# Six accumulator banks and two transpose banks instead of four and four

### What is the reference?

```python
xn = _layernorm(x, axis=-1)
# branch 1
s = silu(einsum('bsh,ih->bsi', xn, w_gate))
_, idx = top_k(-abs(s), I // 2)        # the smaller half
s = s with s[row, idx] = 0
s = s * einsum('bsh,ih->bsi', xn, w_up)
b1 = einsum('bsi,hi->bsh', s, w_down)
# branch 2
base = einsum('bsd,od->bso', xn, W_base) + b_base
h = einsum('nd,erd->ner', xn, A_w)     # 8 experts, rank 16
moe = einsum('ner,ne,eor->no', h, w, B_w) * 2.0
x = x + b1 + base + moe
```

### Which lines change?

The eight PSUM banks are divided anew: six instead of four for accumulators, two instead of four for transposes. In the up and the down projection the accumulators are taken in turn from the six, by the running number g = 4 * window + m, and the matmul that opens accumulator g waits until number g - 6 has been emptied (before: the same m of the window before, which is g - 4). Gate, routing and base projections go on using the first four banks. All transposes now alternate between two banks.

```diff
-        quad = [en(nc.psum_tensor(f"q{i}", [128, 512], F32)) for i in range(4)]
-        pt16 = [en(nc.psum_tensor(f"pt{i}", [128, 128], F16)) for i in range(4)]
-        NPTB = 4
+        quad = [en(nc.psum_tensor(f"q{i}", [128, 512], F32)) for i in range(6)]
+        pt16 = [en(nc.psum_tensor(f"pt{i}", [128, 128], F16)) for i in range(2)]
+        NPTB = 2
...
+                                g = wi * NT + m
+                                bk = quad[g % 6]
                                 if k == 0:
-                                    if wi > 0:
-                                        tensor.wait_ge(vPC, n_vPC(c, wi - 1, m))
+                                    if g >= 6:
+                                        tensor.wait_ge(vPC,
+                                                       c * (NW * NT) + g - 5)
                                     else:
-                                        tensor.wait_ge(aFE,
-                                                       n_aFE(c, NWV - 1, m))
+                                        if g < NT:
+                                            tensor.wait_ge(aFE,
+                                                           n_aFE(c, NWV - 1, g))
+                                        elif c > 0:
+                                            tensor.wait_ge(vEP, c * (NWV * NT))
                                 mm = mark(tensor.matmul(
-                                    quad[m][:, 0:wl],
+                                    bk[:, 0:wl],
...
+                                g = hw * NT + m
+                                bk = quad[g % 6]
                                 if k == 0:
                                     tensor.wait_ge(
                                         aPT,
                                         c * NPT + 128 + NT + (m + 1) * IT)
-                                    if hw > 0:
-                                        tensor.wait_ge(vEP, n_vEP(c, hw - 1, m))
+                                    if g >= 6:
+                                        tensor.wait_ge(vEP,
+                                                       c * (NWV * NT) + g - 5)
+                                    else:
+                                        tensor.wait_ge(
+                                            vPC, c * (NW * NT) + NW * NT)
...
                                 mm = mark(tensor.matmul(
-                                    quad[m][:, 0:512], lhs,
+                                    bk[:, 0:512], lhs,
...
                         dc(vector.tensor_tensor(
                             out=S[:, m * I + w:m * I + w + wl],
                             in0=S[:, m * I + w:m * I + w + wl],
-                            in1=quad[m][:, 0:wl], op=OP.mult), vPC)
+                            in1=quad[g % 6][:, 0:wl], op=OP.mult), vPC)
...
                         n = di(vector.tensor_tensor(
-                            out=out32[p], in0=quad[m][:, 0:512],
+                            out=out32[p], in0=quad[(hw * NT + m) % 6][:, 0:512],
```

### Where does the old version spend its time?

How to read it: one execution, slowest core, us unless ns; L and a number is a source line. 1 busy time by engine, 2 the same in 40 slices (tenths; PEclk the granted TensorE clock), 3 DMA queues, 4 the chain that set the end, 5 groups by cost and what they waited for, 6 DMA issues and landing times.

```text
span 5888.9 us, 51349 instructions; the slowest of 8 cores (5870.5 to 5888.9 us)
## 1 busy us (share of the span) xinstructions
PE 4404.3 (75%) x20408; PEld 1988.5 (34%) x20408; DVE 1320.0 (22%) x1928; ACT 1215.5 (21%) x1522; POOL 548.1 (9%) x640
## 2 busy tenths in 40 slices
PE   5999867500499999797859999674005999998978
PEld 2444423200144454343324444232002444543433
DVE  2000053688400000000020000537884000000000
ACT  2000143666300030000010001436663000400000
POOL 0111101000011101110101111010000111010100
PEclk9999988755799988898969999887557999898989
DMA  6999967500499968999959999685005999699998
GB/s 125 147 145 147 127 89 121 88 0 0 66 144 145 144 94 134 158 145 151 151 125 147 145 147 130 87 127 81 0 0 74 145 144 143 86 143 151 152 151 142
DMA packets 669369, 683.02 MB, mean 116 GB/s; under 512 B 31184, under 2 KB 651728, under 8 KB 668112
## 3 DMA queue, kind: packets, MB, share of 16 engines
q0 software_dynamic: 631120, 612.61, 74.6%
q1 hardware_dynamic: 38016, 67.13, 3.6%
HBM read 1267.07 MB, written 25.17 MB: 219 GB/s over the span
## 4 chain that ended last, share of the span: by engine, by line
PE 69%; ACT 11%; DVE 8%; DMA 7%; issue 4%; SPq 1%; DVEq 0%; ACTq 0%; POOL 0%; POOLq 0%
PE q L507 21%; PE q L370 20%; PE q L470 19%; ACT sc L592 10%; PE q L428 7%; DMA xs<-x 3%; DMA wst<-wbT 2%; PE pt L486 2%; DVE S L815 1%; DVE st L757 1%; DMA ovr<-x 1%; DVE lns L653 1%; ACT S L541 0%; DMA ffn_scr<-ffst 0%; DVE ovr L829 0%
## 5 line engine op out<-in xcount | busy, mean ns | idle before, releaser
L470 PE MATMUL q<-wst,xT 128*128 128x512 f16 (+1 forms) x5632 | 1223.3, 376 | 899.7 <-DVE S L815 880.7
L507 PE MATMUL q<-wst,S 128*128 128x512 f16 x4128 | 1151.8, 387 | 184.1 <-DVE ovr L834 184.1
L370 PE MATMUL q<-wst,xT 128*128 128x512 f16 (+1 forms) x5632 | 1219.0, 375 | 24.0 <-ACT S L541 9.4
L470 PEld LDWEIGHTS q<-wst,xT 128*128 128x128 f16 x5632 | 549.2, 98 | 1574.2 <-issue 964.8
L592 ACT ACTIVATE sc<-ovr,st 128x6400 f16<-128x6400 f16 x144 | 810.6, 5629 | 256.1 <-DVE st L794 216.6
L370 PEld LDWEIGHTS q<-wst,xT 128*128 128x128 f16 x5632 | 548.3, 98 | 694.5 <-issue 83.1
L769 DVE TENSOR_SCALAR_CACHE_REDUCE sc<-ovr,st 128x4608 f16<-128x4608 f16 x144 | 721.7, 5012 | 65.5 <-ACT sc L592 47.9
L507 PEld LDWEIGHTS q<-wst,S 128*128 128x128 f16 x4128 | 410.7, 99 | 701.9 <-issue 236.1
L428 PE MATMUL q<-wst,xT 128*128 128x512 f16 x2048 | 482.3, 401 | 147.5 <-DMA wst<-wbT 143.0
L507 PE MATMUL q<-wst,sc 128*128 128x512 f16 x1376 | 532.7, 387 | 20.5 <-DVE ovr L834 15.2
L829 DVE TENSOR_TENSOR ovr<-q,ffst 128x512 f32<-128x512 f32 x64 | 44.2, 690 | 1500.3 <-PE q L507 1347.2
(11 more groups left out here) (79 smaller groups left out, 1206.4 us busy)
## 6 DMA issues: line engine op xcount, KB each, us to landing
wst<-wgT POOLq DMA_DIRECT2D x168, 1024.0 KB, 10.7
wst<-wuT POOLq DMA_DIRECT2D x168, 1024.0 KB, 11.0
wst<-wdT POOLq DMA_DIRECT2D x160, 1024.0 KB, 11.6
wst<-wbT POOLq DMA_DIRECT2D x64, 1024.0 KB, 11.5
ovr<-x SPq DMA_DIRECT2D x8, 2048.0 KB, 8.4
xs<-x SPq DMA_DIRECT2D x64, 256.0 KB, 5.6
y<-ovr SPq DMA_DIRECT2D x64, 256.0 KB, 5.3
wst<-wdT POOLq DMA_DIRECT2D x16, 768.0 KB, 9.9
```

The lines of the kernel that those rows point to most:

```text
L370: mm = mark(tensor.matmul(quad[m][:, 0:wl], xT[:, k * 512 + m * 128: k * 512 + (m + 1) * 128], wst[:, slot * SLOTB + kk * wl: slot * SLOTB ...
L470: mm = mark(tensor.matmul(quad[m][:, 0:wl], xT[:, k * 512 + m * 128: k * 512 + (m + 1) * 128], wst[:, slot * SLOTB + kk * wl: slot * SLOTB ...
L507: mm = mark(tensor.matmul(quad[m][:, 0:512], lhs, wst[:, slot * SLOTB + kk * 512: slot * SLOTB + (kk + 1) * 512], start=(k == 0), stop=(k ...
```

### How long did it take before?

| what | before |
|---|---|
| median of 2 runs | 5891.65 us |
| the profiled execution's own time | 5890.52 us |
| its span, slowest core | 5888.9 us |
| granted TensorE clock, mean | 0.866 |
| TensorE busy | 4404.3 us, 75% of the span |
| L470 up matmuls: busy, idle before them | 1223.3 us, 899.7 us (880.7 us until L815 on VectorE) |
| L507 down matmuls: busy, idle before them | 1151.8 + 532.7 us, 184.1 + 20.5 us (most until L834 on VectorE) |
| L486 transposes of S | 688 of them |
| software DMA queue (the weights) | 612.61 MB, 74.6% of 16 engines' span |
| DMA share and rate, up stage of the first chunk (1560 to 2140 us) | 1.01, 142 GB/s |

### Faster or slower?

The edit hardly moved the run time (+0.31%).

| what | before | after |
|---|---|---|
| ratio after to before | 1 | 1.0031, 95% interval 1.0018 to 1.0043 |
| span of the profiled execution, slowest core | 5888.9 us | 5909.1 us |
| its granted TensorE clock | 0.866 | 0.866 |
| on that core, idle ahead of the down matmuls, until VectorE / until weights | 199.3 us / 5.2 us | 15.6 us / 82.2 us |
| on that core, idle ahead of the transposes of S, until ScalarE | 2.7 us | 117.5 us |

1.0031 of 5891.65 us is about 5910 us, against 5785 us predicted.

The account below looks back on a forecast made before the run. TensorE, busy 75% of the span, was taken to set the time. Minus 200 (down), minus 52 (up), plus 114 and 10 (transposes) gave minus 128 us; some 20 given back made 5785 us, 5735 to 5865 in 8 of 10 cases.

Parts of the forecast that it names:

- minus 200 us in the down projection: Down projection, 14 window borders of 14.3 us each: 11.6 us less waiting plus some 2.7 us of slow matmuls, minus 200 us.
- minus 52 us in the up projection: Up projection, 42 borders: of 1.6 us lost per window about 0.4 us left, with two VectorE products ahead instead of four.
- plus 124 us for transposes on two banks: Transposes of S plus 114 us, entirely exposed between up and down, and the layer norm's transposes plus 10 us.
- about 20 us given back to the DMAs: Weights stream without pauses, with residual traffic on top and the DMA share near full: some 20 us given back, a guess.
- Transposes of S: Between up and down: two banks allow one transpose per 0.36 us against 0.19; 688 times 0.17 us, plus 114 us.
- The layer norm's transposes: Layer norm: its transposes on two banks mostly hide behind the next load, plus 10 us.
- the border: Down projection, between windows: the fourth matmul needs only the second epilogue, starting at 2300.16 instead of 2311.75, 11.6 us less.
- the 38 us that were to come from matmuls no longer running slowly behind a pause: Down projection: matmuls after each border's pause take 0.59 us against 0.38, some 2.7 us more per border, 14 borders.
- The strongest way to the other side: DMA cannot exceed its present rate, both gains vanish, transposes leave about 6015 us; chance of over 2% slower 0.04.

### Why was the prediction wrong?

It forecast 5785 us from four terms: minus 200 us in the down projection, minus 52 us in the up projection, plus 124 us for transposes on two banks, and about 20 us given back to the DMAs. The kernel took 1.0031 of the time before, about 5910 us. (Two sums are slightly off as written: 688 times 0.17 us is 117, not 114, and 42 times 1.2 us is 50, not 52.)

On one core, followed through both traces, the last matmul came 24 us later instead of 108 us earlier. Of these 132 us, 75 are lost gain in the down projection beyond the 20 us given back, 31 stand in the stage of routing, which the prediction put at nothing, 17 in the transposes of S, 7 in the up projection and 2 in the layer norm.

**The main cause.** Two transpose banks cost more than six accumulators gain. On that core the transposes of S grew by 131 us, the stage of routing, base projection and selection by 31 us and the layer norm by 12 us, 174 us in all; up and down shrank by 45 and 105 us, 150 us. (On the mean of the eight cores: 166 us lost, 155 us gained.) With the six accumulators kept and four transpose buffers restored (the two spare accumulators lent to the transposes) the kernel took 0.9755 of the time before, interval 0.9727 to 0.9783, and the transposes of S fell from 134 back to 68 us a chunk.

**Up: right.** Two of VectorE's products instead of four stand ahead of the next window's fourth matmul, as forecast: windows every 28.03 us instead of 29.23, minus 45 us against 52 forecast.

**Transposes of S: right in kind, 17 us too small (131 us against 114).** The round trip of 0.72 us, from the loading of a bank to its next loading behind ScalarE's copy, was read from the first transposes of a series, while the granted clock was still high. Then the clock stands at 0.50 (1.2 GHz of the two levels), in both kernels, where TensorE does nothing but small transposes, and a pair on two banks takes 0.77 us. It stood there too where the transposes did not wait: in the kernel before TensorE was busy 54 of 55 us. The windows view of the kernel after, for a stretch at the start of these transposes and one further in, and last of the kernel before (the stretch and its length in us; busy us and count of PE, PEld, DVE, ACT, POOL; granted clock; DMA share; GB/s):

```profile
2147.70:2151.00 3.30, 1.98 (x10) 0.91 (x10) 0.70 (x3) 1.90 (x9) 0.00 (x0) 0.85 1.11 166
2156.00:2280.00 124.00, 69.02 (x320) 33.60 (x320) 0.00 (x0) 69.41 (x321) 0.00 (x0) 0.50 0.00 1
...
2160.00:2215.00 55.00, 53.97 (x282) 29.41 (x281) 0.00 (x0) 54.01 (x282) 0.00 (x0) 0.50 0.01 1
```

Half of 0.77 is 0.38 us a transpose; minus 0.19 us, times 688, gives the 131 us. The layer norm's transposes cost 12 us against 10 forecast.

**Routing transposes: left out, 31 us on that core and 24 us on the mean of the eight.** There are only eight in the kernel, and the prediction passed over them. But they are emptied by ScalarE copies that stand behind the first bisection passes. With four banks no transpose has to wait for a copy; with two, the third and fourth wait a pass or more each, and the base projection starts about 30 us late. That the late start reaches the end of the stage is shown by giving these eight alone four buffers: the kernel took 0.9990 of the time before instead of 1.0031, and the stage took 833 and 828 us in the two chunks on the mean of the eight cores, instead of 844 and 841; in the kernel before it took 833 and 829.

**Down: the border was right, what follows it was not; 95 us of the gain are missing.** At the border between two windows TensorE waits about a microsecond for VectorE, as forecast (15.6 us in all instead of 199.3: 184 us saved where 162 were forecast). The failed step is the guess that the DMAs take back 20 us: TensorE's waits for weights alone rose from 7 to 82 us. With them failed the 38 us that were to come from matmuls no longer running slowly behind a pause: the busy time of the down matmuls stayed at 1683 us. The new pauses brought slow matmuls of their own: in a stretch of 3.1 us behind one of 2.60 us the granted clock was 0.51, where it had been 1.00 ahead of the pause, and three matmuls took 1.48 us instead of 0.81. The 75 and the 38 us, less the 22 us saved beyond the forecast, are most of the 95.

Before, the long pause let the residual reads and stores run while no weights were consumed. The DMAs then had time left: in the 40 us from a border on (GB/s in slices of 1 us) they moved up to 385 GB/s and then stood still for some 8 us.

```profile
GB/s 164 154 182 205 222 335 385 287 252 269 257 219 219 246 307 315 290 239 87 6 0 0 0 0 0 0 0 11 135 158 88 79 148 195 173 166 193 135 88 166
```

Now they run beside weights needed at full pace. The DMA view of the kernel after, for the 40 us from a border on and for the next 40 us (GB/s in 40 equal slices; queues with packets, MB, share of 16 engines; issues with count, KB each, median us to landing):

```profile
GB/s 113 151 157 152 120 155 242 236 228 195 204 220 215 194 261 237 211 179 147 142 138 182 255 231 238 292 260 243 215 161 180 196 177 161 121 154 167 125 181 205
DMA packets 6672, 7.64 MB, mean 191 GB/s; under 512 B 260, under 2 KB 5646, under 8 KB 6670
...
q0 software_dynamic: 4942, 4.99, 88.2%
q1 hardware_dynamic: 1728, 2.62, 22.6%
...
wst<-wdT POOLq DMA_DIRECT2D x5, 1024.0 KB, 14.6
```

```profile
DMA packets 5669, 5.74 MB, mean 143 GB/s; under 512 B 96, under 2 KB 5667, under 8 KB 5667
...
q0 software_dynamic: 5667, 5.71, 102.8%
...
wst<-wdT POOLq DMA_DIRECT2D x4, 1024.0 KB, 10.6
```

With 2.62 MB of residual traffic, 4.99 MB of weights land in 40 us, 125 GB/s, and a piece takes 14.6 us. A piece of 8 steps is consumed in 6.9 us (32 matmuls of 0.216 us) and asked for two pieces ahead, so it has 13.8 us: at 14.6 us it is late, at 10.6 us it is not. So the weights arrive late in the first tens of microseconds after each border, 82.2 us in all. With the residual reads left out, in one execution, the waits for weights were 21.1 us, the matmuls were busy for 1652 us and the down stage took 627 and 620 us in the two chunks, which is the forecast gain. With six half-size ring slots instead of three the waits were still 59.8 us, and 51 to 62 us on seven of the eight cores, so a longer reach alone was not a sure remedy; on the eighth they were 1.7 us.

**The strongest way to the other side** that the prediction named (a DMA rate that cannot rise at all, so that both gains vanish) did not happen: the rate passed 200 GB/s after borders and the up projection kept its gain.

What stays open is where the rate at a border is spent, in the DMA engines or in HBM. The Trainium skill, HBM Reference, section "Specifications (TRN2)", gives about 358 GB/s effective per core when both cores of a pair stream. An estimate of the reads and writes of HBM in those 40 us, with weights counted twice since they are read as f32, is (2 x 4.99 + 2.62) MB / 40 us = 315 GB/s: near that figure, below it, and no run here separates the two. Two measurements speak against a fixed ceiling at 315 GB/s. The same estimate for the first 19 us from a border on in the kernel before, which held TensorE up for 14 of them, is (2 x 1.99 + 2.62) MB / 19 us = 347 GB/s. And with the half-size slots one core moved 177 GB/s for 600 us from the start of its down projection, where its neighbour, with the same program and the same residual traffic, moved 166 and waited for weights.

### What carries over to other kernels?

When buffers are moved from one use to another, price every user of the side that shrinks, the rare ones too: what matters is not how many instructions there are but what stands ahead of the instruction that frees their buffer. Look also for uses that are never live at the same time; here the same banks serve both, and the change is then worth 2.4%. When a pause is removed, ask which transfers used it: the border traffic was free as long as TensorE stood still, and took back about half of the gain when it did not.

### What did the runs show of the hardware that was not expected?

- The transposes of S ran at a granted clock of 0.50 in all but their first microseconds, whether they waited for their copies (TensorE busy 69 of 124 us) or hardly at all (54 of 55 us). A round trip measured at the start of the series, just behind full-rate matmuls (0.72 us), was 6% too short for the rest (0.77 us).
- With 2.62 MB of other traffic in 40 us the time from issue to landing of 1 MB of weights went from 10.6 to 14.6 us, while the total rate rose from 143 to 191 GB/s. With the residual reads left out, and 1.05 MB of other traffic in the 40 us, it was 11.6 us.
- With six half-size ring slots the 146 us for which the base projection had waited for weights were gone, but on the core followed its stage gained 13 us in one chunk and nothing in the other: the time came back as waits for ScalarE (128 us). A wait named in the profile is not yet the limit of its stage.
